# Low parts of the cross attention's keys on GpSimd, a new order of values and query turns, and two-tensor rounding steps

**Profiler page.** How to read it: one execution, slowest core, us unless ns; L and a number is a source line. 1 busy time by engine, 2 the same in 40 slices (tenths; PEclk the granted TensorE clock), 3 DMA queues, 4 the chain that set the end, 5 groups by cost and what they waited for, 6 DMA issues and landing times.

```text
span 215.0 us, 5203 instructions
## 1 busy us (share of the span) xinstructions
PE 207.1 (96%) x1680; PEld 141.3 (66%) x1680; DVE 166.6 (77%) x386; ACT 152.2 (71%) x684; POOL 112.3 (52%) x168
## 2 busy tenths in 40 slices
PE   7999999999999899999999999999999999999995
PEld 7659962674885465665566556655665669677995
DVE  3485866569469989999999999999996476663763
ACT  2256167439679999999999999999996155263420
POOL 4770038101458689889897768787776160200000
PEclk9999999999999999999999999999999999999999
DMA  5854118925910253498698533321000000006800
GB/s 138 308 136 92 50 53 252 215 75 148 287 57 18 69 134 103 132 209 163 167 169 252 138 99 97 101 77 27 2 2 3 0 3 3 0 6 176 207 10 24
DMA packets 38488, 22.58 MB, mean 105 GB/s; under 512 B 4889, under 2 KB 37310, under 8 KB 38334
## 3 DMA queue, kind: packets, MB, share of 16 engines
q1 hardware_dynamic: 38318, 22.20, 40.0%
q10 hardware_dynamic: 144, 0.07, 0.1%
HBM read 17.63 MB, written 4.36 MB: 102 GB/s over the span
## 4 chain that ended last, share of the span: by engine, by line
PE 68%; ACT 21%; issue 5%; DMA 2%; POOL 1%; DVE 1%; SPq 0%; ACTq 0%; DVEq 0%
ACT arena L698 13%; PE PS L1320 9%; PE PS L1341 8%; PE PS L1327 7%; ACT arena L689 4%; PE PS L1473 4%; PE PS L1482 4%; PE PS L1474 3%; PE PS L1131 3%; PE PS L1096 3%; PE PS L1063 3%; PE PS L1230 3%; PE PS L1074 2%; PE PS L1083 2%; PE PS L1410 2%
## 5 line engine op out<-in xcount | busy, mean ns | idle before, releaser
L920 DVE TENSOR_REDUCE mD<-PS 128x4 fp32r<-128x512 f32 x128 | 82.7, 671 | 3.6 <-PE PS L1320 2.3
L698 ACT ACTIVATE arena<-PS 128x128 f32<-128x128 f32 x256 | 77.9, 457 | 0.0
L698 ACT ACTIVATION_READ_ACCUMULATOR arena<-PS 128x1 f32 x256 | 73.5, 391 | 0.0
L1320 PE MATMUL PS<-qst,kst 128*128 128x512 f32 x128 | 55.0, 432 | 1.6 <-ACT arena L698 1.0
L689 ACT ACTIVATE arena<-PS 128x512 f32<-128x512 f32 x64 | 48.8, 762 | 0.4 <-PE PS L1327 0.4
L529 POOL TENSOR_TENSOR half<-arena 128x512 f32<-128x512 f32 x31 | 39.7, 1282 | 13.4 <-ACT arena L689 13.2
L1327 PE MATMUL PS<-mD,minus_r 128*128 128x512 f32 x128 | 43.9, 382 | 0.3 <-DVE mD L920 0.3
L1320 PEld LDWEIGHTS PS<-qst,kst 128*128 128x128 f32 x128 | 23.9, 187 | 23.4 <-issue 9.1
L1341 PE MATMUL PS<-arena,vs 128*32 128x256 f32 x512 | 34.1, 385 | 0.0
L1327 PEld LDWEIGHTS PS<-mD,minus_r 128*128 128x128 f32 x128 | 24.0, 188 | 4.6 <-DVE mD L920 1.8
L439 POOL TENSOR_TENSOR rstd<-mv,mhalf 128x1 f32<-128x1 f32 x12 | 6.6, 553 | 36.6 <-DVE mv L764 36.4
(11 more groups left out here) (215 smaller groups left out, 337.2 us busy)
## 6 DMA issues: line engine op xcount, KB each, us to landing
kst<-kscr SPq DMA_DIRECT2D x64, 128.0 KB, 2.8
kscr<-khi SPq DMA_DIRECT2D x8, 256.0 KB, 3.1
kscr<-arena SPq DMA_DIRECT2D x8, 256.0 KB, 3.2
big<-wscr SPq DMA_DIRECT2D x2, 640.0 KB, 9.1
cx<-in_ctx_dram SPq DMA_DIRECT2D x4, 256.0 KB, 4.2
cx<-in_ctx_dram SPq DMA_DIRECT2D x1, 1024.0 KB, 8.1
big<-wscr SPq DMA_DIRECT2D x2, 256.0 KB, 3.6
wxq<-in_L_xattn_Wq_dram SPq DMA_DIRECT2D x4, 64.0 KB, 3.9
```

What stands on the lines that cost most here:

```text
L698: last = nc.scalar.activation(ex[:, t % TSLOTS, k % G, h, :], PS[:, k % SBANKS, T * h:T * h + T], ACT.Exp, scale=SCALE, accum_out=z[:, t % ...
L920: v.tensor_reduce(mD[:, k % MSLOTS, :], PS[:, k % SBANKS, :].rearrange("p (h t) -> p h t", h=GH), AX.X, ALU.max).then_inc(d_max_ready, 1)
L1320: mm(PS[:, k % SBANKS, :], kst[:, t // 2 % KPAIRS, G * (t % 2) + g, :], qst[:, t // NT, g, :, :].rearrange("p h t -> p (h t)"), start=True ...
```

**Old kernel.**

- time, median of 3 runs: 217.68 us (217.38 to 217.85)
- the profiled execution: time, span: 216.78 us, 215.0 us
- TensorE busy: 207.1 us, 96% of the span
- VectorE busy: 166.6 us, 77%
- ScalarE busy: 152.2 us, 71%
- GpSimd busy: 112.3 us, 52%
- the chain that ended last: TensorE 68%, ScalarE 21%, issue 5%, DMA 2%, GpSimd 1%, VectorE 1%

**Computes.**

```python
x = x + _L0_xattn_ref(_layernorm(x), ctx_1024)
x = x + _L0_attn_ref(_layernorm(x), ...)
x = x + _L0_ffn_ref(_layernorm(x), weight, bias)        # x and weight rounded, blocks of 32
x = x + _L1_xattn_ref(_layernorm(x), ctx_1024, ctx_1024, Wq, bq, Wk, bk, Wv, bv, Wo, bo)
...
def _mx_quantize(t, eps=1e-30):
    blocks = t.reshape(rows, K // 32, 32)
    scales = jnp.maximum(jnp.max(jnp.abs(blocks), axis=-1) / 7.5, eps)
    return _nearest_on_grid(blocks / scales[..., None], _GRID), scales

def _L1_xattn_ref(queries, keys, values, Wq, bq, Wk, bk, Wv, bv, Wo, bo):
    q = (queries @ Wq + bq).reshape(N, L, H, D)
    k = (keys @ Wk + bk).reshape(N, S, H, D)
    v = (values @ Wv + bv).reshape(N, S, H, D)
    sm = jnp.einsum('nlhd,nshd->nlhs', q, k) / math.sqrt(D)
    sm = jax.nn.softmax(sm, axis=1)          # over the queries
    attn = jnp.einsum('nlhs,nshd->nlhd', sm, v).reshape(N, L, H * D)
    return attn @ Wo + bo
```

**Change tried.**

- The low parts of key chunks 2 to 7: ScalarE writes the full keys to the low buffer, and GpSimd subtracts the high part there. TensorE's minus-one passes are gone.
- The values use other PSUM banks; the bias of the first chunk of values is added by VectorE on its way out of PSUM, and ScalarE no longer copies that chunk. The other chunks of values, the turns of the normalised rows (`norm_T(2)`), the first scores and GpSimd's bias additions come in another order.
- In the rounding, three VectorE steps with one tensor and constants become steps with two tensors.
- The masked query bias is computed earlier on VectorE.

```diff
-V_BANK = [4, 5, 6, 4, 5, 4, 6, 7]
+V_BANK = [0, 1, 4, 5, 6, 7, 4, 5]
 K_DVE = 2
-XNT_BANKS = [(6, 7), (0, 7), (0, 7), (4, 7), (2, 1)]
+XNT_BANKS = [(6, 7), (0, 7), (0, 1), (4, 7), (2, 1)]
...
+            def k_lo_pool(k):
+                gp.wait_ge(k_high_ready, k + 1)
+                gp.wait_ge(k_full_ready, k - K_DVE + 1)
+                nc.gpsimd.tensor_tensor(k_parts[k % 4][1], k_parts[k % 4][1].bitcast(F32), k_parts[k % 4][0].bitcast(F32),
+                                        ALU.subtract).then_inc(k_low_pool_ready, 1)
+
+            k_lo_pool(2)
             layer_norm(2)
+            for k in range(3, CHUNKS):
+                k_lo_pool(k)
+
             def bias_values(k):
-                gp.wait_ge(v_rows_ready, k + 1)
+                gp.wait_ge(v_rows_ready, k)
                 rows = vx[:, k // 4, 4 * (k % 4):4 * (k % 4) + 4, :]
                 nc.gpsimd.tensor_tensor(rows, rows, rowb[:, RB_XV:RB_XV + 1, :].broadcast_to([128, 4, D]),
                                         ALU.add).then_inc(v_biased_ready, 1)
 
-            bias_values(0)
             layer_norm(3)
-            bias_values(1)
+            for k in (1, 2):
+                bias_values(k)
 
             for g in range(G):
                 gp.wait_ge(d_q_parts_ready, g + 1)
                 nc.gpsimd.tensor_scalar(qst[:, 0, g, 3, :], qsel[:, 0, g, :].bitcast(F32), mask4[:, 3:4], None,
                                         ALU.mult).then_inc(d_queries_pool_ready, 1)
 
-            for k in (2, 3):
-                bias_values(k)
+            bias_values(3)
 
             def scale_values(t):
                 gp.wait_ge(d_rsums_ready, t + 1)
-                if t % 4 == 0:
-                    gp.wait_ge(v_biased_ready, t // 4 + 1)
+                if t == 0:
+                    gp.wait_ge(v_first_ready, 1)
...
-            def k_lo_act(k):
-                act.wait_ge(k_rest_ready, k - K_DVE + 1)
-                if k >= 4:
-                    act.wait_ge(k_stored[k % 4], 32)
-                nc.scalar.activation(k_parts[k % 4][1], PS[:, K_BANK[k], :], ACT.Identity,
-                                     bias=vcol[:, V_XK:V_XK + 1]).then_inc(k_low_act_ready, 1)
+            def k_full(k):
+                nc.scalar.activation(k_parts[k % 4][1].bitcast(F32), PS[:, K_BANK[k], :], ACT.Identity,
+                                     bias=vcol[:, V_XK:V_XK + 1]).then_inc(k_full_ready, 1)
...
+            k_full(3)
             act.wait_ge(wT_psum_ready, 9)
             nc.scalar.copy(wT[:, 8, :], PS[:, 7, 0:128]).then_inc(wT_ready, 1)
             for k in range(4, CHUNKS):
                 k_hi(k)
-                k_lo_act(k - 1)
-            k_lo_act(CHUNKS - 1)
-            v_copy(0)
+                k_full(k)
             act.wait_ge(c_xdT_psum_ready, 1)
             nc.scalar.copy(xnT[:, :, :], PS[:, 7, 0:B * T].rearrange("p (b t) -> p b t", b=B)).then_inc(c_xdT_ready, 1)
 
 
-            for k in range(1, 3):
+            for k in range(1, 4):
                 v_copy(k)
             xnT_copy(2)
-            v_copy(3)
+            v_copy(4)
             act.wait_ge(consts_dve_ready, 3)
 
             def queries_high(g):
@@ -670,13 +679,13 @@
             queries_high(1)
             spread_queries(0)
             queries_high(2)
+            queries_high(3)
+            v_copy(5)
             spread_queries(1)
-            queries_high(3)
+            v_copy(6)
             spread_queries(2)
-            v_copy(4)
             spread_queries(3)
-            for k in range(5, CHUNKS):
-                v_copy(k)
+            v_copy(7)
...
-                link(v.tensor_scalar(qsc[:, 0:nb], qam[:, 0:nb], 1.0 / GRID_MAX, 1e-30, ALU.mult, ALU.max))
+                link(v.scalar_tensor_tensor(qsc[:, 0:nb], qam[:, 0:nb], 1.0 / GRID_MAX, qtiny[:, 0:nb], ALU.mult, ALU.max))
                 link(v.reciprocal(qrc[:, 0:nb], qsc[:, 0:nb]))
                 link(v.tensor_tensor(blk(t[0]), blk(src), wide(qrc), ALU.mult))
 
-                link(v.tensor_scalar(t[1].bitcast(I32), t[0].bitcast(I32), EXPONENT, None, ALU.bitwise_and))
-                link(v.tensor_scalar(t[2], t[1], 1.0, None, ALU.max))
+                link(v.scalar_tensor_tensor(t[1].bitcast(I32), t[0].bitcast(I32), EXPONENT, t[0].bitcast(I32), ALU.bitwise_and, ALU.bitwise_and))
+                link(v.scalar_tensor_tensor(t[2], t[1], 1.0, t[1], ALU.max, ALU.max))
...
+            dve.wait_ge(consts_pool_ready, 3)
+            v.tensor_scalar(vcol_odd[:, :], vcol[:, V_XQ:V_XQ + G], oddq[:, 0:1], None, ALU.mult).then_inc(consts_dve_ready, 1)
...
+            dve.wait_ge(kv_psum_ready, CHUNKS + 1)
+            v.tensor_tensor(vx[:, 0, 0:4, :], PS[:, V_BANK[0], :].rearrange("p (j d) -> p j d", j=4),
+                            rowb[:, RB_XV:RB_XV + 1, :].broadcast_to([128, 4, D]), ALU.add).then_inc(v_first_ready, 1)
...
-                   start=True, stop=k < K_DVE, skip_group_check=True).then_inc(kv_psum_ready, 1)
-
-            def keys_rest(k):
-                pe.wait_ge(k_high_ready, k + 1)
-                mm(PS[:, K_BANK[k], :], minus_r[:, :], k_parts[k % 4][0], start=False, stop=True,
-                   skip_group_check=True).then_inc(k_rest_ready, 1)
+                   start=True, stop=True).then_inc(kv_psum_ready, 1)
...
-            keys_rest(2)
...
             keys(4)
-            keys_rest(3)
-            keys(5)
-            keys_rest(4)
-            for k in range(6, CHUNKS):
-                pe.wait_ge(k_low_act_ready, k - 4)
+            for k in range(5, CHUNKS):
+                pe.wait_ge(k_full_ready, k - 4)
                 keys(k)
-                keys_rest(k - 1)
-            pe.wait_ge(k_low_act_ready, 4)
+            residual(3, 0)
             values(0)
-            keys_rest(CHUNKS - 1)
-            residual(3, 0)
+            values(1)
             pe.wait_ge(c_xd_ready, 1)
             for b in range(B):
                 last = nc.tensor.transpose(PS[:, 7, T * b:T * b + T], xn[:, b, :], ident[:, :])
             last.then_inc(c_xdT_psum_ready, 1)
-            pe.wait_ge(k_low_act_ready, 5)
-            values(1, (0,))
             residual(3, 1)
+            pe.wait_ge(k_full_ready, 4)
+            values(2, (0,))
             pe.wait_ge(c_xdT_ready, 1)
             pe.wait_ge(wT_ready, 9)
             for b in range(B):
@@ -1285,22 +1288,22 @@
                    skip_group_check=True).then_inc(proj_psum_ready, 1)
 
 
-            values(1, (1,))
-            pe.wait_ge(k_low_act_ready, 6)
-            values(2)
+            values(2, (1,))
+            pe.wait_ge(k_full_ready, 5)
+            values(3)
+            pe.wait_ge(k_full_ready, 6)
+            values(4, (0,))
+            pe.wait_ge(v_first_ready, 1)
+            norm_T(2, (0,))
+            values(4, (1,))
             pe.wait_ge(v_rows_ready, 1)
-            values(3)
-            norm_T(2)
-            pe.wait_ge(v_rows_ready, 2)
-            values(4)
+            norm_T(2, (1,))
+            values(5, (0,))
             pe.wait_ge(xnT_ready, 6)
             for g in range(G):
                 if g == 2:
                     pe.wait_ge(x_bias_ready, 3 * B)
                 mm(PS[:, g, 0:B * T], wxq[:, g, :, :].rearrange("d c r -> d (c r)"), xf, start=True, stop=True).then_inc(d_q_psum_ready, 1)
-            pe.wait_ge(v_rows_ready, 4)
-            values(5)
-            values(6)
...
-                if k == G:
-                    pe.wait_ge(v_rows_ready, 6)
+                if k in (4, 5):
+                    pe.wait_ge(v_rows_ready, k + 2)
...
-            for k in range(AHEAD):
-                scores(k)
+            values(5, (1,))
+            pe.wait_ge(v_rows_ready, 2)
+            values(6)
+            scores(0)
+            pe.wait_ge(v_rows_ready, 3)
             values(7)
+            scores(1)
+            scores(2)
```

More of the change, by code:

```diff
@@ L146, in perceiver @@
         qam = sb("qam", [128, B * D // QB])
+        qtiny = sb("qtiny", [128, B * D // QB])
         qsc = sb("qsc", [128, B * D // QB])
@@ L234, in perceiver @@
         k_low_dve_ready = sem("k_low_dve_ready")
-        k_rest_ready = sem("k_rest_ready")
-        k_low_act_ready = sem("k_low_act_ready")
+        k_full_ready = sem("k_full_ready")
+        k_low_pool_ready = sem("k_low_pool_ready")
         k_stored = [sem(f"k_stored{n}") for n in range(4)]
@@ L268, in perceiver @@
         d_queries_act_ready = sem("d_queries_act_ready")
+        v_first_ready = sem("v_first_ready")
         d_queries_pool_ready = sem("d_queries_pool_ready")
@@ L364, in store_keys @@
                 for part, ready, n in ((0, k_high_ready, k + 1),
-                                       (1, k_low_dve_ready, k + 1) if k < K_DVE else (1, k_low_act_ready, k - K_DVE + 1)):
+                                       (1, k_low_dve_ready, k + 1) if k < K_DVE else (1, k_low_pool_ready, k - K_DVE + 1)):
                     sp.wait_ge(ready, n)
@@ L388, in _ @@
                 if n == 1:
-                    sp.wait_ge(v_rows_ready, CHUNKS)
```

(20 more changed lines are left out.)

**Forecast.** TensorE was taken to bound the cross attention's entry. Gains of 0.4, 1.0, 0.45 and about 0.4 us, summed as 2.3, less 0.3 for GpSimd and buffer reuse, left 2.0: 215.7 us, range 214.7 to 217.3.

**Outcome.** Slower: a run takes 2.1% more time than it did.

| | before | after |
|---|---|---|
| time, median | 217.53 us (217.07 to 217.85, 6 runs) | 221.89 us (221.48 to 222.94, 6 runs) |
| ratio, 95% interval | | 1.0206 (1.0183 to 1.0230) |
| span of the profiled execution | 215.0 us | 220.3 us |

What follows compares the result with a forecast made beforehand.

Steps and rivals of the forecast that it cites:

- The step that failed: Five low parts on GpSimd, 1.27 us each, 49.9 to 56.3, beside the layer norm's power; with late stores, 0.3 us off.
- The way to the other side: GpSimd's subtractions at 2.5 us beside VectorE's rounding end near 62.4, power near 63.6; about 221 us; slower given 0.12.
- The turn of the self attention's maxima: Without the minus-one pass of 0.42 us at 36.19, the max turn comes about 0.4 us earlier.
- The product with the rounded rows: TensorE's product, at 56.42 before, starts near 55.4 once keys and ScalarE's value copy no longer precede it: 1.0 us gained.
- Half a chunk of values fewer before the queries: Between the layer norm's last turn and the queries, 0.45 us of values in place of 0.89: 0.45 us gained.
- the last chunk of values moved among the scores: values(7), 0.89 us at 65.58 ahead of the first shift, moves among the scores; maxima then bound the shift: about 0.4 us.
- The steady loop keeps its pace: The loop behind the cross attention's entry runs as before, so 2.0 us of gain come through to the end.
- The chain of waits stays on TensorE: Around the cross attention's entry, TensorE sets the time from 44.8 us almost to the first exponentials at 67 us.

**Why the prediction was wrong.**

The main cause: GpSimd's five subtractions ran just beside VectorE's rounding chain, and five of the chain's steps each took about 0.95 us longer, until the GpSimd instruction under way was nearly over. The chain grew from 4.5 to 9.4 us, and it lay on the path. With the subtractions cut to one column and all else kept, the rounding took 4.75 us and the kernel 215.61 us, against 217.79 before and 221.89 for the change.

- **The step that failed** is the term for the subtractions. The prediction let the five low parts run on GpSimd for 6.4 us (49.9 to 56.3), took 0.3 us off for a late layer norm and late stores, and costed VectorE's rounding steps by rows in which GpSimd did nothing: 0.42 us each. Beside a subtraction they took 1.32 to 1.38, and the small one 1.12 in place of 0.17. That is 0.95 + 0.90 + 1.09 + 1.08 + 0.94 = 4.96 us against the lengths before. About 0.27 of it are the two-tensor forms that the prediction had counted. Rows taken from a stretch where the other engine idles cannot price work that is moved beside it.
- **The way to the other side** was told as GpSimd slowed by VectorE, with the layer norm's power late, at about 221 us. The time came near, the mechanism was the reverse. GpSimd lost little, 6.81 us in place of 6.35 for five, and was idle for 5.36 us before the power; VectorE's chain was held. That the time came near was luck.
- **A second loss had no term at all.** The longer rounding left TensorE without work for 4.8 us (55.0 to 59.8), and its granted clock was then at 0.50 (1.2 GHz) until about 63.6 us. With that wait filled by unused products the clock stayed at 1.0 and the kernel took 220.42 us: the clock's part is about 1.5 us.
- **The turn of the self attention's maxima** 0.4 us earlier without the minus-one pass: right. From the start of the first key turn (`k0T`) to it the kernel after took 5.51 us in place of 5.97.
- **The product with the rounded rows** 1.0 us earlier: with the subtractions cut to one column it took 5.93 us from the start of the rounding in place of 6.58, so 0.65. The turns, the residual and half a chunk of values still stand between the rounded rows and the product, 1.2 us (54.43 to 55.61) in place of the 0.8 estimated.
- **Half a chunk of values fewer before the queries, and the last chunk of values moved among the scores**, 0.85 us together: 0.92 us. From the product to the first exponential it took 9.65 us in place of 10.57, again in that kernel.
- **The steady loop keeps its pace:** right within 0.3 us. From the first exponential to the end of the span it took 148.0 us before and 148.3 after, so an earlier or later start of it comes through to the end.
- **The chain of waits stays on TensorE** almost to the first exponentials: not in full. In the kernel before it ran over ScalarE from 54.93 to 56.37, and over ScalarE, VectorE and GpSimd from 61.08 to 64.87. No term rested on that.

So the sum of the gains was near: 2.3 us forecast, 2.2 measured (217.79 less 215.61) with the subtractions cut to one column, and 1.9 by the traces (33.34 us from `k0T` to the first exponential in place of 35.28). Only the product's gain was clearly mis-sized, 0.65 us in place of 1.0. What the change loses on top is 4.8 us for the waiting steps (220.42, the kernel with TensorE's wait filled, less 215.61) and 1.5 us for the clock.

The trace of the kernel before already held the sign of the failed step. The same layer norm step on 128x128 from SBUF, the on-chip memory that both engines read, took 0.34 us, and 0.75 us beside a GpSimd addition:

```profile
28.46 0.34 DVE L775 TENSOR_SCALAR xn<-x,mv,rstd 128x128 f32<-128x128 f32 x1
29.24 0.75 DVE L775 TENSOR_SCALAR xn<-x,mv,rstd 128x128 f32<-128x128 f32 x1 [0.44 <-POOL rstd L439]
```

```profile
29.18 0.73 POOL L477 TENSOR_TENSOR xb<-x,rowb 128x256 f32<-128x256 f32 x1
```

A step on 128x4 (the masked query bias) took 0.51 us at 59.64, beside GpSimd's addition from 58.85 to 60.12, and 0.22 us in the kernel after, away from it. The layer norm step at 58.92 that reads PSUM lost nothing beside the same addition: 0.41 us, as at 58.31.

Is it a share of bandwidth, or waiting for whole instructions? With each subtraction cut into four, the same data were read, and a step lost at most 0.25 us in place of 0.95: it waits for the instruction it meets. That kernel took 219.19 us; its GpSimd work had grown from 6.81 to 9.99 us and held up the layer norm's power. The form of the rounding steps was not the cause: with one-tensor steps in place of the two-tensor ones these steps took 1.12 to 1.25 us and the kernel 222.36 us. The rounding was 0.3 us shorter there, and the work behind it 0.8 us longer, as the low clock covered more of it.

The Trainium skill has this in "SBUF — State Buffer", section "Who interferes with whom": VectorE and GpSimd share a pair of ports as an exclusive lock, which a VectorE instruction takes when it has two inputs in SBUF (beside a GpSimd instruction that reads SBUF) or runs in a two-port performance mode; the other engine is then blocked fully, for the whole instruction. The traces agree on who waits: the steps with two inputs in SBUF (1.32 to 1.38 us in place of 0.42) and the one-tensor steps (1.25 in place of 0.29) do, while the reciprocal (0.20 us) ran at its usual length. They agree less on the whole instruction: a rounding step and a subtraction together took 1.40 us, where their lengths alone, 1.27 and 0.42 one after the other, would be 1.69. About 0.3 us of the two recorded lengths overlap; which part of them is not shown.

On the clock, "TensorE: Matmul & The Clock Gate" of the Trainium skill, Part 1, says that an idle TensorE falls back to 1.2 GHz; the trace agrees, with a granted clock of 0.50 after an idle stretch of 4.8 us.

What stays open: the lock itself is not seen in a trace, only lengths that fit it. Whether a GpSimd instruction with only one input would hold the rounding steps as long, and what the change would bring with complete low parts made at a time when VectorE's chain does not run, was not tried.

**What to carry to other kernels.**

Before moving elementwise work from TensorE or ScalarE to an idle GpSimd, look at what VectorE does in SBUF in that stretch: if a chain of dependent VectorE steps on the critical path runs beside it, a step that reads SBUF can lose most of one GpSimd instruction, whatever that step's own size. Not every step does: the reciprocal and the step that reads PSUM lost nothing here. The trace shows it as long busy steps and not as waits, so compare the length of the same step beside GpSimd's work and away from it, in the kernel as it is, before the move is priced (here 0.75 us and 0.34). Shorter GpSimd instructions shorten each wait but lengthen GpSimd's total; and a wait that grows on TensorE must be priced with the clock that it costs afterwards.

**What the runs showed of the hardware that was not expected.**

- A VectorE step on 8 elements a row (0.17 us alone) took 1.12 us beside a GpSimd subtraction of 128x512: it lost 0.95 us, as the steps of 128x256 did (0.90 to 0.96).
- GpSimd's instructions lose little in return: 1.36 us each on average in place of 1.27. The last three, behind a large step, took 1.44 to 1.46 us, the first two 1.27.
- Four GpSimd subtractions of 128x128 take 2.0 us (9.99 us for twenty) beside VectorE's work and 1.71 us away from it, against 1.36 and 1.27 for one of 128x512.
- TensorE's granted clock stayed at the lower level from about 60 to 63.6 us although TensorE was busy again from 59.8.
